# Twelve-layer decoder stack in one kernel: weight products formed on the chip, PSUM banks alternated in the nets

### What is the reference?

```python
# lin: gate                     g = silu-like gate of (y @ w_g1.T + b_g1) @ w_g2.T + b_g2
# one: scores                   (y @ Wq) @ (ctx @ Wk).T
# tree                          gate = sigmoid((y @ Wq.T) @ routers.T); ret = leaf_probs @ leaf_values
#                               out = ret @ Wout_w.T + Wout_b
# lha                           softmax over k and q, then q @ (k.T v), 8 heads of 64
# mls
ig = transpose(gate_in @ igate_w.T + igate_b); fg = transpose(gate_in @ fgate_w.T + fgate_b)
log_f_cum = cumsum(log_sigmoid(fg))
log_D = where(ltr, log_f_cum[..., :, None] - log_f_cum[..., None, :] + ig[..., None, :], -inf)
D = exp(log_D - max(log_D)); C = (qh @ kh.T) / sqrt(dh) * D
# ttt
V = shifted @ Wp.T; proj_err = Vc @ init_A; proj_in = Z @ init_B.T
dA = Vc.T @ proj_in; dB = proj_err.T @ Z
# ... clipped, subtracted from init_A, init_B
out = x @ Wb.T + (Z @ B_eff.T) @ A_eff.T * 2
# dia: query i attends key i alone, so attention is its value
out = (ctx @ Wv.T + bv) @ Wo.T + bo
```

### What does the change do?

- Ahead of unit 0, `fold_pe` and `fold_act` form products of weights that neighbour each other (tree's Wq with the routers, the leaf values with Wout; one's Wq with Wk; dia's Wv with Wo, and its bias; lin's two gate weights and biases; ttt's Wp with A), and put them where one of the two weights stood. For that the weights of tree, one, dia, lin and ttt are loaded ahead of mha's and moe's. The layers then use one product where they used two.
- dia is no layer of its own any more: its product is accumulated into ttt's output, its bias is added on GpSimd.
- In the nets, the halves of the inner units alternate between the banks (`(e + second) % 2`), the second product begins with the first half, and the next net's first half is made before this net's result has been added.
- lha's wide stages are split into one for each bank.
- mls: the two gate products are one of 40 columns wide; the argument of the exponential is one contraction over 40 rows in place of two over 8 and 128; GpSimd writes the constant rows. ttt's two middle products share one PSUM range.
- `ORDER` and `STAGES` are new throughout.

```diff
 def nets_pe(k, pe, u, name, nets, weights, count):
+
+
     mm, w, sl = k.nc.tensor.matmul, k.w[name], u.sl
+
+    def hidden(e, second):
+        yield f"{name}_h{e}" + "ab"[second]
+        if second and e:
+            pe.wait_ge(*u.done(f"{name}_added{e - 1}"))
+        elif e:
+            pe.wait_ge(*u.done(f"{name}_act{e - 1}b"))
+        elif not second:
+            pe.wait_ge(*u.done(f"{name}_shifted"))
+        if e == 1 and not second:
+            pe.wait_ge(*u.done(f"{name}_wT"))
+        for f in (2 * second, 2 * second + 1):
+            last = mm(sl.ps[:, (e + second) % 2, (f % 2) * 256:(f % 2 + 1) * 256], w[f"W1_{e}"][:, f * P:(f + 1) * P],
+                      sl.yT[:, :], start=True, stop=True)
+        last.then_inc(u.signals(f"{name}_h{e}" + "ab"[second]), 1)
+
+    def result(e, second):
+        yield f"{name}_y{e}" + "ab"[second]
+        pe.wait_ge(*u.done(f"{name}_act{e}" + "ab"[second]))
+        if e == 0 and second:
+            pe.wait_ge(*u.done(f"{name}_wT"))
+        for j in range(TILES) if second else (0,):
+            out = sl.ps[:, e % 2, tok(j)]
+            for f in range(2 if second and j == 0 else 0, FF if second else 2):
+                last = mm(out, sl.e[:, f * 256 + j * P:f * 256 + (j + 1) * P], w[f"W2_{e}"][:, f * P:(f + 1) * P],
+                          start=(f == 0), stop=(f == FF - 1 and e > 0))
+            if e == 0 and second:
+                last = mm(out, sl.wT[:, tok(j)], w["b2"], start=False, stop=True)
+        last.then_inc(u.signals(f"{name}_y{e}" + "ab"[second]), 1)
+    yield from hidden(0, 0)
     for e in range(nets):
-        for h in (0, 1):
-            stage = f"{name}_h{e}" + "ab"[h]
-            yield stage
-            if h == 0:
-                pe.wait_ge(*u.done(f"{name}_added{e - 1}" if e else f"{name}_shifted"))
-            for f in (2 * h, 2 * h + 1):
-                last = mm(sl.both[:, f * 256:(f + 1) * 256], w[f"W1_{e}"][:, f * P:(f + 1) * P], sl.yT[:, :],
-                          start=True, stop=True)
-            last.then_inc(u.signals(stage), 1)
+        yield from hidden(e, 1)
+        yield from result(e, 0)
         if e == 0:
-            yield from weightsT_pe(k, pe, u, name, weights, count, (f"{name}_act0a", f"{name}_act0b"))
-        yield f"{name}_y{e}"
-        pe.wait_ge(*u.done(f"{name}_act{e}a"))
-        pe.wait_ge(*u.done(f"{name}_act{e}b"))
-        if e == 0:
-            pe.wait_ge(*u.done(f"{name}_wT"))
-        for j in range(TILES):
-            for f in range(FF):
-                last = mm(sl.b0[:, tok(j)], sl.e[:, f * 256 + j * P:f * 256 + (j + 1) * P],
-                          w[f"W2_{e}"][:, f * P:(f + 1) * P], start=(f == 0), stop=(f == FF - 1 and e > 0))
-            if e == 0:
-                last = mm(sl.b0[:, tok(j)], sl.wT[:, tok(j)], w["b2"], start=False, stop=True)
-        last.then_inc(u.signals(f"{name}_y{e}"), 1)
+            yield from weightsT_pe(k, pe, u, name, weights, count, (f"{name}_act0b",))
+        yield from result(e, 1)
+        if e < nets - 1:
+            yield from hidden(e + 1, 0)
 
 
 def added_dve(k, dve, u, name, e, nets, weight, following):
     v, sl = k.nc.vector, u.sl
     stage = f"{name}_added{e}" if e < nets - 1 else f"{name}_x"
     yield stage
-    dve.wait_ge(*u.done(f"{name}_y{e}"))
+    dve.wait_ge(*u.done(f"{name}_y{e}b"))
     if e:
         dve.wait_ge(*u.done(f"{name}_added{e - 1}"))
     for j in range(TILES):
-        last = v.scalar_tensor_tensor(out=sl.x[:, j, :], in0=sl.b0[:, tok(j)], scalar=weight(j),
+        last = v.scalar_tensor_tensor(out=sl.x[:, j, :], in0=sl.ps[:, e % 2, tok(j)], scalar=weight(j),
...
-    mm(sl.b0[0:8, 256:512], w["Wg1T"], sl.yT[:, :], start=True, stop=True)
+    mm(sl.b0[:, 256:512], w["Wg2T"], sl.yT[:, :], start=True, stop=True)
...
     for j in range(TILES):
-        k.nc.tensor.transpose(sl.b0[:, tok(j)], sl.b[:, tok(j)], k.ident)
-    mm(sl.b0[:, 256:512], w["Wg2T"], sl.d[:, 0:256], start=True, stop=True).then_inc(u.signals("lin_kt_psum"), 1)
+        last = k.nc.tensor.transpose(sl.b0[:, tok(j)], sl.b[:, tok(j)], k.ident)
+    last.then_inc(u.signals("lin_kt_psum"), 1)
...
-    mm(sl.b0[:, 256:512], w["Wk"], sl.ctxT[:, :], start=True, stop=True)
+    pe.wait_ge(k.folded, 1)
+    mm(sl.b0[:, 256:512], w["WqkT"], sl.ctxT[:, :], start=True, stop=True)
-    mm(sl.b0[:, 0:256], w["Wq"], sl.yT[:, :], start=True, stop=True).then_inc(u.signals("one_projected"), 1)
-    yield "one_scores"
-    pe.wait_ge(*u.done("one_qk"))
+    pe.wait_ge(*u.done("one_k"))
     for b in range(SLOT_BATCHES):
-        last = mm(sl.b0[half(b), (b // HALVES) * SEQ:(b // HALVES + 1) * SEQ], sl.a[:, bat(b)],
-                  sl.a[:, 256 + b * SEQ:256 + (b + 1) * SEQ], start=True, stop=True)
+        last = mm(sl.b0[half(b), (b // HALVES) * SEQ:(b // HALVES + 1) * SEQ], sl.yT[:, bat(b)],
+                  sl.a[:, bat(b)], start=True, stop=True)
     last.then_inc(u.signals("one_scores"), 1)
...
-    mm(sl.b0[:, 0:256], w["WqT"], sl.yT[:, :], start=True, stop=True).then_inc(u.signals("tree_projected"), 1)
-    yield "tree_logit"
-    pe.wait_ge(*u.done("tree_q"))
-    for j in range(TILES):
-        last = mm(sl.b1[:, j * LEAVES:(j + 1) * LEAVES], sl.a[:, tok(j)], w["routersT"], start=True, stop=True)
+    for j in range(TILES):
+        last = mm(sl.b1[:, j * LEAVES:(j + 1) * LEAVES], sl.yT[:, tok(j)], w["routersT"], start=True, stop=True)
     last.then_inc(u.signals("tree_logit"), 1)
...
-    yield "tree_ret"
+    yield "tree_out"
     pe.wait_ge(*u.done("tree_leafT"))
-    for h in range(2):
-        last = mm(sl.b1[:, 0:256], w["leaves"][:, h * P:(h + 1) * P], sl.d[:, h * 256:(h + 1) * 256],
-                  start=(h == 0), stop=(h == 1))
-    last.then_inc(u.signals("tree_ret"), 1)
-    yield "tree_out"
-    pe.wait_ge(*u.done("tree_rT"))
-    for j in range(TILES):
-        last = mm(sl.b0[:, tok(j)], sl.a[:, 256 + j * P:256 + (j + 1) * P], w["WoT"], start=True, stop=True)
+    for j in range(TILES):
+        for h in range(2):
+            last = mm(sl.b1[:, tok(j)], sl.d[:, h * 256 + j * P:h * 256 + (j + 1) * P], w["leaves"][:, tok(h)],
+                      start=(h == 0), stop=(h == 1))
     last.then_inc(u.signals("tree_out"), 1)
 
...
+    for j in range(TILES):
+        yield f"lha_q_psum{j}"
+        pe.wait_ge(*u.done(f"lha_kshift{j}"))
+        mm(sl.ps[:, j, :], sl.yT[:, tok(j)], w["Wq"], start=True, stop=True).then_inc(u.signals(f"lha_q_psum{j}"), 1)
...
-    for name, out in (("WfT", sl.b0[0:8, 0:256]), ("WiT", sl.b0[0:8, 256:512])):
-        for j, src in enumerate((sl.yT, sl.ctxT)):
-            last = mm(out, w[name][:, 8 * j:8 * j + 8], src[:, :], start=(j == 0), stop=(j == 1))
+    for j, src in enumerate((sl.yT, sl.ctxT)):
+        last = mm(sl.b0[0:40, 0:256], w["WfiT"][:, 40 * j:40 * j + 40], src[:, :], start=(j == 0), stop=(j == 1))
     last.then_inc(u.signals("mls_gates"), 1)
     yield "mls_arg_psum"
     pe.wait_ge(*u.done("mls_arg"))
+    pe.wait_ge(*u.done("mls_rows"))
     for b in range(SLOT_BATCHES):
         j = b // HALVES
         cd = (sl.c, sl.d)[j][:, (b % HALVES) * 512:(b % HALVES + 1) * 512]
-        out = sl.ps[half(b), j, :]
-        mm(out, sl.b[:, 256 + b * SEQ:256 + (b + 1) * SEQ], k.const["rows_of_8"], start=True, stop=False)
-        last = mm(out, k.const["ones8"], cd, start=False, stop=True)
+        last = mm(sl.ps[half(b), j, :], sl.b[:, 256 + b * SEQ:256 + (b + 1) * SEQ], cd, start=True, stop=True)
     last.then_inc(u.signals("mls_arg_psum"), 1)
...
+            pe.wait_ge(*u.done("mls_shift"))
+        qm = sl.a[:, 0:512].rearrange("p (h t) -> p h t", h=2)
+        for b in (0, 2, 1, 3):
+            own = (g + b // HALVES) % 4
+            r = slice(32 * own, 32 * own + 32)
+            last = mm(sl.ps[half(b), b // HALVES, own * P:(own + 1) * P].rearrange("p (h t) -> p h t", h=2),
                       sl.ctxT[r, bat(b)], qm[r, :, bat(b)], start=True, stop=True,
-                      tile_position=(32 * g, (b % HALVES) * SEQ))
...
     nxt, z = sl.b[:, 0:128], sl.b[:, 128:256]
+    k.nc.tensor.transpose(sl.b0[:, 128:256], z, k.ident)
     mm(sl.b0[:, 0:128], nxt, w["WpT"], start=True, stop=True)
-    mm(sl.b0[:, 128:256], w["WpT"], nxt, start=True, stop=True)
-    mm(sl.b0[:, 256:384], z, k.ident, start=True, stop=True)
-    mm(sl.b0[:, 384:400], z, w["BT"], start=True, stop=True).then_inc(u.signals("ttt_p1"), 1)
-    yield "ttt_p2"
-    pe.wait_ge(*u.done("ttt_s1"))
-    mm(sl.b1[:, 0:16], sl.c[:, 128:256], w["A"], start=True, stop=True).then_inc(u.signals("ttt_p2"), 1)
+    mm(sl.b0[:, 256:272], z, w["BT"], start=True, stop=True)
+    mm(sl.b0[:, 272:288], nxt, w["A"], start=True, stop=True).then_inc(u.signals("ttt_p1"), 1)
...
-    mm(sl.b0[0:16, 256:512], w["BT"], sl.yT[:, :], start=True, stop=True).then_inc(u.signals("ttt_mid_psum"), 1)
+    mm(sl.b0[64:80, 0:256], w["BT"], sl.yT[:, :], start=True, stop=True).then_inc(u.signals("ttt_mid_psum"), 1)
     yield "ttt_out"
```

(120 more changed lines are left out.)

340 lines of the change are left out of this document (158 added, 182 removed).

### What did one profiled run look like?

The page is one execution under the profiler, slowest core; times in us unless marked ns, Lnnn a source line. Parts: engine busy times, 40 slices in busy tenths (PEclk is TensorE's granted clock), DMA queues, the critical chain, the costliest instruction groups (busy, mean ns, idle before and its releaser), DMA issues.

```text
span 2155.1 us, 41157 instructions
## 1 busy us (share of the span) xinstructions
PE 1988.5 (92%) x16384; PEld 1606.8 (75%) x16384; DVE 1433.1 (66%) x4604; ACT 1087.5 (50%) x2192; POOL 347.3 (16%) x598
## 2 busy tenths in 40 slices
PE   3899998999999998899999999889999999998999
PEld 2688866687788776676888877666788887765788
DVE  5643678767754676778766665687677546788664
ACT  1365655343355656634346766643335667654332
POOL 2100112212110111222111101121211002112210
PEclk9699999899999999999999999999999999998999
DMA  7000000000000000000000000000000000000000
GB/s 277 1 1 1 1 1 1 6 11 6 12 6 6 1 2 1 6 1 11 9 13 2 6 1 1 1 6 7 11 7 11 6 1 1 1 2 1 2 3 8
DMA packets 11279, 24.45 MB, mean 11 GB/s; under 512 B 1232, under 2 KB 9936, under 8 KB 10576
## 3 DMA queue, kind: packets, MB, share of 16 engines
q1 hardware_dynamic: 11088, 21.83, 2.8%
HBM read 19.73 MB, written 2.10 MB: 10 GB/s over the span
## 4 chain that ended last, share of the span: by engine, by line
PE 76%; DVE 12%; ACT 9%; issue 2%; DMA 1%; POOL 1%; SPq 0%; DVEq 0%; ACTq 0%
PE ps L762 19%; PE ps L750 17%; PE ps L1346 2%; PE ps L565 2%; PE ps L1229 1%; PE ps L1334 1%; PE ps L578 1%; PE ps L429 1%; ACT e L824 1%; PE ps L572 1%; PE ps L1237 1%; PE ps L1355 1%; ACT L824 1%; PE ps L1335 1%; PE ps L1182 1%
## 5 line engine op out<-in xcount | busy, mean ns | idle before, releaser
L824 ACT ACTIVATE e<-ps,w_moe 128x256 f32<-128x256 f32 x576 | 238.5, 472 | 141.9 <-PE ps L750 139.8
L762 PE MATMUL ps<-w_moe,e 128*128 128x128 f32 x2304 | 290.3, 279 | 11.5 <-ACT e L824 10.8
L762 PEld LDWEIGHTS ps<-w_moe,e 128*128 128x128 f32 x2304 | 277.1, 194 | 27.4 <-ACT e L824 17.3
L750 PE MATMUL ps<-yT,w_moe 128*128 128x256 f32 x1152 | 292.3, 386 | 3.2 <-DVE x L777 2.6
L402 POOL TENSOR_SCALAR rstd<-mv 128x2 f32<-128x2 f32 (+1 forms) x224 | 55.2, 246 | 1404.2 <-DVE mv L394 1181.5
L750 PEld LDWEIGHTS ps<-yT,w_moe 128*128 128x128 f32 x1152 | 205.1, 191 | 38.0 <-issue 9.1
L777 DVE SCALAR_TENSOR_TENSOR x<-ps,w,x 128x128 f32<-128x128 f32 x384 | 115.9, 343 | 161.1 <-PE ps L762 160.4
L750 PE MATMUL ps<-yT,w_ffn 128*128 128x256 f32 x768 | 201.8, 395 | 4.4 <-DVE g L678 3.2
L762 PE MATMUL ps<-w_ffn,e 128*128 128x128 f32 x1536 | 196.7, 282 | 9.8 <-DVE e L1760 7.0
L762 PEld LDWEIGHTS ps<-w_ffn,e 128*128 128x128 f32 x1536 | 186.0, 196 | 20.0 <-issue 13.3
L404 POOL TENSOR_TENSOR rstd<-rstd,powers 128x2 f32<-128x2 f32 (+1 forms) x224 | 172.9, 772 | 18.7
(11 more groups left out here) (355 smaller groups left out, 3889.0 us busy)
## 6 DMA issues: line engine op xcount, KB each, us to landing
w_moe<-w_moe_dram SPq DMA_DIRECT2D x1, 4714.5 KB, 17.9
w_ffn<-w_ffn_dram SPq DMA_DIRECT2D x1, 3152.0 KB, 18.4
ctxv<-ctxv_dram SPq DMA_DIRECT2D x16, 136.0 KB, 2.3
x<-x_dram SPq DMA_DIRECT2D x16, 128.0 KB, 2.3
ctxT<-ctxT_dram SPq DMA_DIRECT2D x16, 128.0 KB, 2.3
out_dram<-x SPq DMA_DIRECT2D x16, 128.0 KB, 1.8
w_const<-w_const_dram SPq DMA_DIRECT2D x1, 1485.0 KB, 6.5
w_lha<-w_lha_dram SPq DMA_DIRECT2D x1, 1088.0 KB, 10.4
```

What stands on the lines that cost most here:

```text
L750: last = mm(sl.both[:, f * 256:(f + 1) * 256], w[f"W1_{e}"][:, f * P:(f + 1) * P], sl.yT[:, :], start=True, stop=True)
L762: last = mm(sl.b0[:, tok(j)], sl.e[:, f * 256 + j * P:f * 256 + (j + 1) * P], w[f"W2_{e}"][:, f * P:(f + 1) * P], start=(f == 0), stop=(f ...
L824: last = a.activation(sl.e[:, f * 256:(f + 1) * 256], sl.both[:, f * 256:(f + 1) * 256], ACT.Silu, bias=w["b1"][:, e * FF + f:e * FF + f + 1])
```

### What were the times without the change?

| | before |
|---|---|
| time, median of 3 (lowest to highest) | 2160.5 us (2148.96 to 2164.11) |
| profiled execution: time, span of the profile | 2156.91 us, 2155.1 us |
| mean granted TensorE clock (1.0 is full) | 0.964 |
| share of the chain that ended last | TensorE 76%, VectorE 12%, ScalarE 9%, issue 2%, DMA 1%, GpSimd 1% |
| of it: the nets' second and first product | 19% and 17% |
| TensorE waits for the normalised y (transposes to yT) | 37.0 us, 13 times, longest 26.4 us |
| loads of moe's, lin's, tree's, ttt's, dia's, one's weights | 4714.5, 455.0, 448.0, 273.0, 192.5, 192.0 KB |

### Did it help?

The edit saved 5.9% of the run time.

| | before | after |
|---|---|---|
| time, median (lowest to highest) | 2155.9 us (2149.0 to 2164.1) | 2028.6 us (2026.8 to 2031.1) |
| ratio, 95% interval | | 0.9409 [0.9369, 0.9449] |
| span of the profile | 2155.1 us | 2026.3 us |
| TensorE busy / not busy | 1988.5 / 166.6 us | 1870.2 / 156.1 us |
| VectorE's share of the span | 66% | 71% |

The account below looks back on a forecast made before the run. TensorE was taken to set the time, busy 1988.5 of 2155.1 us. From 2160.5 us, 124 of removed work and 30 of closed waits went off and 8 for the start came on: 2014 us, range 1970 to 2065 us.

Parts of the forecast that it names:

- the argument of the exponential: In mls, the second matmul of each of eight 512-column pairs goes from TensorE: 19.2 + 17.2 = 36 us.
- the 8 of the start: Weight products ahead of unit 0, with five weight tensors, about a dozen matmuls and ScalarE copies, add 8 us.
- TensorE's removed work: Products in mls, tree, one, lin, dia and ttt that go from TensorE: 124 us less work.
- the gates of mls: In mls the two gate products become one, saving half of 20.4 + 20.6, 20 us.
- together 72 (forecast 67): Products saved in tree, one, lin, dia and ttt, counted as 256-column products: 6.5 x 10.3 = 67 us.
- nearly all of it would leave the time: Since TensorE is the bound, nearly all of its 124 us of removed work should leave the time.
- GpSimd's added work: Work added on GpSimd hides; it got no term in the sum.
- a quarter of the 125 us of waits: TensorE's waits over the kernel, some 125 us: shorter chains per unit close about a quarter, 30 us.
- the last units: At the kernel's end, units with few partners gain most from the closing of waits; no size of its own.
- the first step: Taking 124 us of work from TensorE, nearly all of which should leave the time.
- a bad new order: New fixed order meets other durations: TensorE's waits double from 125 to 250 us, start grows 30, about 2190 us; slower 0.02.

### Why was the prediction right?

The forecast was 2014 us with 1970 to 2065 us, from 2160.5; measured were 2028.6 us. The time lies in the range, 15 us above the likeliest case. The forecast let 146 us go. Between the two profiles the span fell by 128.8 us: TensorE's work fell by 6 us less than forecast, and its time without work by 10.5 us where 22 were forecast (30 less the 8 of the start).

**Main cause.** TensorE is the engine that sets the time (92% busy before and after), and the change took work away from it: 1988.5 us busy became 1870.2 us. With nearly as much work put back in products that nobody reads (111 us busy), all stages, waits and the order unchanged, the time went from 2028.6 to 2125.4 us. So 97 of the 127 us are TensorE's work itself.

**TensorE's removed work: forecast 124 us, found 118 us, in part by luck.** I counted columns and priced them with lines of the profile before. (In mls a unit has four of the 512-column pairs, not the eight that I wrote; their price was read from the lines and stands.) Line by line: the gates of mls 20.6 us (forecast 20); tree 20.3, one 10.3, lin 10.0 and ttt with dia 31.3 us (151.2 to 119.9), together 72 (forecast 67); the argument of the exponential 29 us (forecast 36), as the one product that stayed became dearer, 45.8 us where the eight-row line beside it had taken 38.5. Not foreseen were two small ones: the products of weights at the start kept TensorE busy for 5.5 us, and the products of q and k in mls fell from 42.2 to 29.6 us, with neighbours in other rows and banks. Without these 12.6 us, for which I had no term, the removed work would have been some 106 us. These lines make about 129 us, and the total is 118: time in which products of two lines overlap counts for both, and all lines of TensorE together make 2271.9 us before and 2184.2 after. So a price by line is approximate, and the totals are the measure. The granted clock was also a little lower after, 0.959 against 0.964, and a slower clock makes the same work longer.

**That nearly all of it would leave the time: nearly.** 0.87 of each us did in the run with the work put back. The kernel before and the changed kernel with the bank changes of the nets and of lha undone, both with an order from the same search and on different chips, differ by 104.6 us of TensorE's work and by 75 us of time (2117.1 and 2042.2): the time in which TensorE had nothing to do grew from 136.3 to 170.2 us. The other engines have about as much to do for a unit as before (VectorE 1433.1 and 1445.8 us), and it fits that waits for them which the missing work used to cover now show; VectorE's share of the span rose from 66% to 71%, and its share of the chain that ended last from 12% to 16%. GpSimd's added work, which I had as hidden, is in that chain with 2% where it had 1%.

**The step that missed: a quarter of the 125 us of waits, 30 us, would close.** They closed by 8: after the first 54 us TensorE was without work for 133.4 us before and 125.7 us after, and from 1000 to 1500 us it was busy 468.9 and 468.6 us. Nor did the last units gain most: from 1500 us on TensorE waited 5.5% of the time before and 5.7% after. The mechanism was there. With the nets' stages, waits and banks as before (each net starts in the bank of the last result and waits for its addition) and the rest of the change kept, the time rose from 2016.1 to 2035.9 us, at an equal busy time of TensorE and 17 us more of waiting; with lha's stages whole as well it was 2042.2 us. What I left out is that the first step works against it: taking work from the engine that sets the time opens waits, and the banks had first to close these. The price of the banks is not sharp: two searched orders of the same changed kernel gave 2016.1 and 2028.8 us, so the banks of nets and lha are worth 13 to 26 us, with the single order of the kernel without them left as it was.

On the banks, the Trainium skill says in "PSUM — Partial Sum Buffer", section "Summary: rules for kernel authors", that what reads PSUM while a matmul runs should target a different bank, or at least a different quadrant. The run with the nets as before fits that: with the next net's first half in the other bank it can be written before the last result has been read, and TensorE's waits for the addition to x were 1.2 us with it and 6.5 us without.

**The order: left out of the sum.** I named a bad new order as the way to a slower kernel, and gave a good one no price. The kernel before, with nothing but another order, took 2117.1 us instead of 2161.5 us; the changed kernel gained only 0 to 12 us from such a search. Some of the 44 us go with the granted clock: against those executions of the kernel before that had a clock as high (0.971; 0.967 to 0.969 with the new order), 25 to 30 us are left. At searched orders the whole change is worth 88 to 101 us, not 127. That the remaining 26 to 39 us come from the new order is an inference from these four times, clocks and chips included; a kernel with the change and an order as far from the searched one as that of before was not made.

**The start: forecast 8 us, found about 3.** TensorE waited 13.8 us for the last of five weight tensors, formed the products in 5.5 us, and then, up to 30 us, waited 9.7 us for normalised y, where before it had waited 26.4 us for the first. Up to 54 us it had done 20.8 us of work before, and 23.6 - 5.5 = 18.1 us now besides the products.

### What carries over to other kernels?

Where one engine is busy for nine tenths of the span, price a change by the work it takes from that engine, and expect somewhat less than that: here 0.87 us of time came back for each us put back, and without the bank changes about 0.7 us were gained for each us removed (one pair of kernels). The waits that stay are not a fixed stock to take a share of; removing work opens some, and better buffering first pays for these. Where the order of stages is fixed by hand or by a search, give the order a term of its own, with both signs, and compare variants only at orders that were found in the same way, with more than one such order for a difference of 1%. Look at the mean granted clock of each execution as well: here one kernel took 2142 to 2168 us with a clock of 0.971 to 0.958.

### What did the runs show of the hardware?

- Products of q and k in mls, with 32 rows and 64 columns of the array each, took 42.2 us when four neighbouring ones had the same rows, and 29.6 us when neighbours had other rows and another PSUM bank, though the mean one took longer (289 and 302 ns). It is no matter of the order of stages: the line took 41.4 us in the kernel before with a searched order, and 29.0 to 30.4 us in all five variants of the changed kernel. No run changed the rows and banks alone. The Trainium skill describes this in "TensorE: Matmul & The Clock Gate", section "Part 3: Packing small matmuls — row/col tiling": several small products at their own tile positions run at the same time in one array; and "TensorEngine Tiling (Array Packing)", section "Restrictions and Gotchas", keeps different row tiles out of one bank at one time. The trace agrees with the first; for the second there is only that the new sequence of products uses two banks.
- The busy time of a line is not the work of a line. A product starts before the one ahead of it has ended, and where they belong to different lines, both lines have that time. The first of these two ends at 1200.10 us, 0.16 us after the second began (start us, us):

```profile
1199.51 0.59 PE L1206 MATMUL ps<-w_lha,yT 128*128 128x512 f32 x1
1199.94 1.03 PE L769 MATMUL ps<-yT,w_moe 128*128 128x256 f32 x4
```

  Between two kernels that differ by how the nets' second product is cut into stages, the lines of that product differ by 34 us (516.7 and 483.0 us), and TensorE in all by 1.2 us.
- The mean granted clock of TensorE was lower in the kernels with less TensorE work: 0.950 to 0.964 in the executions of the changed kernel and its variants without added work, 0.958 to 0.972 in those of the kernel before, of the same with a searched order, and of the changed kernel with work put back. No run shows the cause.
- Forming the products of weights was cheap for TensorE but not at its usual speed. Three of its ten lines in the first 30 us of the changed kernel:

```profile
L1782 PE MATMUL ps<-w_tree 128*128 128x256 f32 x2 | 1.2, 700 | 13.8 <-DMA w_ttt<-w_ttt_dram 13.8
L1784 PE MATMUL ps<-w_tree 128*128 128x128 f32 x4 | 1.1, 422 | 0.0
...
L1785 PE MATMUL ps<-w_one 128*128 128x128 f32 x2 | 0.6, 421 | 0.0
```

A product of 128 columns takes 421 ns there and 276 ns in the nets from 1950 to 2026 us, and the rows give a granted clock of 1.00 for both stretches. The 421 ns are what such a product takes at the lower of the two levels. In the kernel before, from 71 to 97 us, the granted clock was 0.50 (1.2 of 2.4 GHz):

```profile
71.00:97.00 26.00, 22.81 (x153) 16.48 (x146) 18.27 (x49) 7.25 (x12) 4.51 (x6) 0.50 0.00 1
```

```profile
L549 PE MATMUL ps<-w_const,a 128*128 128x128 f32 x4 | 1.1, 421 | 0.0
```

So TensorE, which had done nothing before, seems to have worked at the lower level during the first products, though the rows say 1.00. That is read from the durations alone.
